# Attention and feed-forward on eight cores: value matmuls one item later, bulk loads spread over later heads, a slot of its own for the second head

**Trace summary.** One profiled execution on the slowest core, in us unless ns is written; L12 is line 12 of the kernel. 1 busy time (PEld: TensorE's weight loads), 2 busy tenths in 40 slices (PEclk: granted clock), 3 DMA queues, 4 the chain that ended last, 5 costly groups with the idle time before them and its releaser, 6 DMA issues.

```text
span 3724.6 us, 48213 instructions; the slowest of 8 cores (3699.1 to 3724.6 us)
## 1 busy us (share of the span) xinstructions
PE 3571.5 (96%) x17015; PEld 1650.7 (44%) x17360; DVE 1012.6 (27%) x1509; ACT 1016.1 (27%) x1733; POOL 258.0 (7%) x342
## 2 busy tenths in 40 slices
PE   7997999999998899999999999999999999999998
PEld 3443444444443344444444444444444444444443
DVE  0056778777875532000000000052200000000005
ACT  2402777777776321110101010001111010101000
POOL 1001011111111210000000000000000000000000
PEclk9998999999999999999999999999999999999999
DMA  9524112221222454443444344544443444344452
GB/s 170 120 51 88 26 36 39 45 44 30 45 28 61 123 120 75 80 79 72 87 91 78 71 78 79 93 124 78 80 75 73 79 91 85 74 79 79 73 89 82
DMA packets 87234, 286.22 MB, mean 77 GB/s; under 512 B 25952, under 2 KB 46688, under 8 KB 61664
## 3 DMA queue, kind: packets, MB, share of 16 engines
q0 software_dynamic: 40096, 227.03, 33.5%
q1 hardware_dynamic: 46912, 56.09, 5.8%
HBM read 454.73 MB, written 29.49 MB: 130 GB/s over the span
## 4 chain that ended last, share of the span: by engine, by line
PE 89%; DMA 6%; issue 2%; DVE 2%; ACT 1%; POOL 0%; SPq 0%; DVEq 0%; ACTq 0%; POOLq 0%
PE ps L404 47%; PE ps L371 6%; PE ps L377 6%; PE ps L242 5%; PE ps L274 5%; PE ps L260 5%; PE ps L226 4%; PE ps L424 3%; PE ps L313 3%; PE ps L415 3%; DMA rs<-yst 2%; PE ps L290 1%; DMA vec_scr<-rc 1%; DMA K_scr<-kst 1%; ACT yst L597 1%
## 5 line engine op out<-in xcount | busy, mean ns | idle before, releaser
L404 PE MATMUL ps<-b_buf,wring 128*128 128x512 bf16 x4014 | 880.1, 379 | 4.3
L404 PE MATMUL ps<-a_buf,wring 128*128 128x512 bf16 x4014 | 880.1, 379 | 4.3
L620 ACT ACTIVATE PT<-ps 128x512 bf16<-128x512 f32 (+1 forms) x1152 | 625.9, 590 | 374.4 <-PE ps L274 209.3
L475 DVE TENSOR_REDUCE Mcols<-ps 128x1 f32<-128x1024 f32 (+3 forms) x640 | 665.0, 1084 | 133.7 <-PE ps L242 127.8
L404 PEld LDWEIGHTS ps<-a_buf,wring 128*128 128x128 bf16 x4096 | 400.8, 98 | 483.3
L404 PEld LDWEIGHTS ps<-b_buf,wring 128*128 128x128 bf16 x4096 | 400.8, 98 | 483.3
L560 DVE SCALAR_TENSOR_TENSOR silu_t<-ps,w3s_bc 128x512 f32<-128x512 f32 x32 | 20.5, 683 | 1876.3 <-PE ps L415 1874.4
L260 PE MATMUL ps<-PT,V_sb 128*128 128x512 bf16 (+3 forms) x1243 | 416.6, 352 | 32.1 <-ACT yst L597 29.0
L274 PE MATMUL ps<-Qh,Kh 128*128 128x512 bf16 (+3 forms) x1251 | 427.5, 353 | 20.0 <-DMA Qh<-Mst 7.1
L242 PE MATMUL ps<-Kh,Qh 128*128 128x512 bf16 (+3 forms) x1324 | 356.7, 344 | 27.7 <-DVE Mcols L475 14.7
L665 ACT ACTIVATE a_buf<-ps,scales 128x512 bf16<-128x512 f32 x128 | 88.0, 687 | 796.1 <-PE ps L404 796.1
(11 more groups left out here) (75 smaller groups left out, 1494.1 us busy)
## 6 DMA issues: line engine op xcount, KB each, us to landing
wring<-h1t POOLq DMA_DIRECT2D x64, 1024.0 KB, 8.8
wring<-h2t POOLq DMA_DIRECT2D x64, 1024.0 KB, 8.8
wring<-w12t POOLq DMA_DIRECT2D x32, 1024.0 KB, 8.9
b_buf<-w3t POOLq DMA_DIRECT2D x12, 1024.0 KB, 25.2
K_scr<-kst SPq DMA_DIRECT2D x8, 1024.0 KB, 10.7
Kh<-K_scr POOLq DMA_DIRECT2D x16, 512.0 KB, 5.0
Kh<-krows POOLq DMA_DIRECT2D x16, 512.0 KB, 7.6
rb<-vec_scr SPq DMA_DIRECT2D x64, 128.0 KB, 4.6
```

The costliest lines, as they stand in the source:

```text
L404: mm = e.matmul(bank(k % 8), wring[n % NRING][:, c, :], src, start=(c == 0), stop=(c == 31))
L475: e.reduce_max(Mcols[:, j, ch:ch + 1], psum[0:128, 512 * b0:512 * b0 + width], axis=AX.X).then_inc(S["p1mx"], 1)
L620: e.activation(PT[idx % NPT][:, 0:width], bank(idx % 3, n=width), ACT.Exp).then_inc(S["ex"], 1)
```

**Starting point.**

| | before |
|---|---|
| time, median of 3 (lowest, highest) | 3727.91 us (3708.37, 4070.75) |
| the profiled execution | 3726.44 us |
| its span, slowest core | 3724.6 us |
| PE (TensorE) busy | 3571.5 us, 96% |
| DVE (VectorE) busy | 1012.6 us, 27% |
| ACT (ScalarE) busy | 1016.1 us, 27% |
| POOL (GpSimd) busy | 258.0 us, 7% |
| the chain that ended last | PE 89%, DMA 6%, issue 2%, DVE 2%, ACT 1% |

**Computes.**

```python
# x: [4, 4096, 1024]; 16 heads of 64; hidden size 4096
q, k, v = split(x @ W_attn + b_attn)
att = (q @ k.T) / sqrt(64) / temperature + slope[h] * (pos_k - pos_q)   # causal
y = softmax(att) @ v
x = layernorm(x + y @ W_proj + b_proj)
h = silu(x @ w1.T * w1_s) * (x @ w2.T * w2_s)
h = gelu(h @ h1.T * h1_s)
h = gelu(h @ h2.T * h2_s)
out = layernorm(x + h @ w3.T * w3_s)
```

**Patch.** The value matmul of the first item of each group of 512 queries is issued one item later, together with that of the next item. Head 1 gets a slot of its own, in the place of the projection weights, and is loaded right after head 0; the other three slots rotate among heads 2 to 15. The later heads' slots, the projection weights (in four parts, in heads 3 to 6) and the first three ring buffers (in heads 7 to 9) are issued between the scalings of the outputs. The row maxima of head 0 begin two value groups sooner and end three sooner. In the last head the reciprocals have other places, the row of sums of its first group is fetched before the broadcast of the group ahead, and the first three bias adds stand ahead of the last scalings.

```diff
--- before.py
+++ after.py
@@ -20,7 +20,7 @@
 NEG = -1.0e30
 NEG_ROW = -1.0e9
 NSLOT = 3
-SLOT_AT = (68, 44, 56, 32)
+SLOT_AT = (68, 96, 56, 32, 44)
 NRING = 3
 NPT = 6
 DMA = 16
@@ -35,7 +35,8 @@
 
 def _slot(h):
 
-    return (0, 1) if h == 0 else (1 + (h - 1) % NSLOT, (h - 1) // NSLOT + 1)
+
+    return (h, 1) if h < 2 else (2 + (h - 2) % NSLOT, (h - 2) // NSLOT + 1)
 
 
 def _maxima_jobs():
@@ -89,7 +90,13 @@
 
 def _jobs_after(v):
 
-    return [n for n in range(N1) if (14 + 6 * n // 5 if n < N1 - 1 else VGROUPS - 1) == v]
+    return [n for n in range(N1) if (12 + 10 * n // 9 if n < N1 - 1 else VGROUPS - 4) == v]
+
+
+def _values_at(i):
+
+
+    return [(n, (n + 3 + P2[n][1]) // N2) for n in range(N2) if (n + 3 + P2[n][1]) % N2 == i]
 
 
 
@@ -105,7 +112,7 @@
     "zl0", "zl1", "zl2", "xbd", "pj", "za", "st", "ln", "x2d", "x2b", "tr", "fm", "xs0", "xs1", "xs2",
     "w3sl", "g1mm", "g2mm", "sil", "glu", "hmm", "gel", "w3mm", "sc3", "za2", "st2",
     "lnd", "ob", "out0", "out1", "out2", "sx0", "sx1", "sx2",
-] + [f"lx{j}" for j in range(8)] + [f"lw{n}" for n in range(6)] + [f"sl{i}" for i in range(NSLOT + 1)] \
+] + [f"lx{j}" for j in range(8)] + [f"lw{n}" for n in range(6)] + [f"sl{i}" for i in range(NSLOT + 2)] \
   + [f"wr{i}" for i in range(NRING)] + [f"wq{c}" for c in range(8)]
 
 
@@ -282,7 +289,7 @@
         def project(tt):
             e.wait_ge(S["yn"], 4 * (H - 1) + tt // 4 + 1)
             if tt == 0:
-                e.wait_ge(S["wpl"], DMA)
+                e.wait_ge(S["wpl"], 4 * DMA)
             for nh in range(2):
                 if tt >= 1:
                     e.wait_ge(S["za"], 2 * (tt - 1) + nh + 1)
@@ -329,10 +336,9 @@
                     project(tt)
                     if tt >= 2:
                         transposes(tt - 2)
-                if i >= 3:
-                    values(h, i - 3)
-                elif h >= 1:
-                    values(h - 1, N2 - 3 + i)
+                for n, back in _values_at(i):
+                    if h >= back:
+                        values(h - back, n)
         values(H - 1, N2 - 3)
         values(H - 1, N2 - 2)
         values(H - 1, N2 - 1)
@@ -519,12 +525,13 @@
                 row_max(0, n)
         for h in range(H):
             for i in range(N2):
-                late = 9 if h == H - 1 else 15
-                if i == late and h >= 1:
+                if i == 15 and 1 <= h < H - 1:
                     recip(4 * h - 1)
                 for J in range(3):
-                    if i == P2END[J] + late:
+                    if i == P2END[J] + 15 and h < H - 1:
                         recip(4 * h + J)
+                if h == H - 1 and i in (10, 15, 25, 50):
+                    recip(4 * h - 1 + (10, 15, 25, 50).index(i))
                 if h + 1 < H:
                     for n in _jobs_at(i):
                         row_max(h + 1, n)
@@ -693,7 +700,7 @@
 
         def load_head(h):
             s = _slot(h)[0]
-            if h > NSLOT:
+            if h >= NSLOT + 2:
                 e.wait_ge(S["p2mm"], N2 * (h - NSLOT + 1))
             rows = slice(64 * (h % 2), 64 * (h % 2) + 64)
             e.dma_start(out=Kh[s][0:64, :], in_=K_scr[h // 2, rows, :]).then_inc(S[f"sl{s}"], DMA)
@@ -707,8 +714,8 @@
             e.wait_ge(S[f"rb{n % 2}"], DMA * (n // 2 + 1))
             if n >= 1:
                 e.wait_ge(S["yn"], n)
-            if n >= 4 * H - 3:
-                e.wait_ge(S["xbd"], 3 * (n - 4 * H + 4))
+            if n >= 4 * H - 5:
+                e.wait_ge(S["xbd"], 3 * max(n - 4 * H + 4, 1))
             e.tensor_tensor(y_n[rows, h // 2, cols], yst[n % 3][rows, :], rb[n % 2][rows, :], ALU.mult).then_inc(S["yn"], 1)
 
         def load_ring(n):
@@ -718,6 +725,11 @@
                 src = src.rearrange("q a c m -> q (a c) m")
             e.dma_start(out=wring[n % NRING][:], in_=src).then_inc(S[f"wr{n % NRING}"], DMA)
 
+        def load_proj(i):
+            if i == 0:
+                e.wait_ge(S["p2mm"], N2 * 2)
+            e.dma_start(out=Wp_sb[:, 2 * i:2 * i + 2, :], in_=wpt[:, 2 * i:2 * i + 2, :]).then_inc(S["wpl"], DMA)
+
         def ring_free(n):
 
             p, m = divmod(n, 80)
@@ -729,32 +741,31 @@
         for i in range(2):
             e.wait_ge(S[f"stK{i}"], DMA * (len(BLOCKS) // 2))
         load_head(0)
-        e.dma_start(out=Wp_sb[:], in_=wpt[:]).then_inc(S["wpl"], DMA)
+        load_head(1)
         e.wait_ge(S["a_vv"], VGROUPS)
-        for h in range(1, NSLOT + 1):
-            load_head(h)
-        for n in range(NRING):
-            load_ring(n)
         for h in range(H - 1):
-            if h >= 2 and h + 2 < H:
-                load_head(h + 2)
             for n in range(max(4 * h - 1, 0), 4 * h + 3):
                 norm_y(n)
+                if n == 4 * h and h + 2 < H:
+                    load_head(h + 2)
+                if n == 4 * h + 1 and 3 <= h < 7:
+                    load_proj(h - 3)
+                if n == 4 * h + 1 and 7 <= h < 7 + NRING:
+                    load_ring(h - 7)
 
 
         def add_bias(tt):
             e.wait_ge(S[f"zl{tt % 3}"], DMA * (tt // 3 + 1))
-            e.wait_ge(S["yn"], 4 * H - 3 + min(tt // 3, 3))
+            e.wait_ge(S["yn"], 4 * H - 3 + min(tt // 3, 3) - (2 if tt < 3 else 0))
             e.tensor_tensor(zb[tt % 3][:], zb[tt % 3][:], bproj[:], ALU.add).then_inc(S["xbd"], 1)
 
         e.wait_ge(S["p2mm"], N2 * (H - 1))
         e.dma_start(out=bproj[:], in_=b_proj[None, :].broadcast_to([128, C])).then_inc(S["bpl"], DMA)
-        norm_y(4 * H - 5)
-        norm_y(4 * H - 4)
         e.wait_ge(S["bpl"], DMA)
         for tt in range(3):
             add_bias(tt)
-        norm_y(4 * H - 3)
+        for n in range(4 * H - 5, 4 * H - 2):
+            norm_y(n)
         for tt in range(3, 6):
             add_bias(tt)
         norm_y(4 * H - 2)
@@ -797,16 +808,22 @@
             e.dma_start(out=dst.rearrange("o p m -> p o m"), in_=kst[n % 2][:]).then_inc(S[f"stK{n % 2}"], DMA)
 
 
+        def sums_in(n):
+            row = 63 if n // 4 % 2 else 64
+            e.wait_ge(S["yev"], n + 1)
+            e.dma_start(out=rs[n % 2][:], in_=yst[n % 3][row:row + 1, :]).then_inc(S[f"rs{n % 2}"], DMA)
+
         def sums_out(n):
 
             h, J = divmod(n, 4)
             cols, rows = slice(512 * J, 512 * J + 512), slice(64 * (h % 2), 64 * (h % 2) + 64)
-            e.wait_ge(S["yev"], n + 1)
-            e.dma_start(out=rs[n % 2][:], in_=yst[n % 3][63 if h % 2 else 64:64 if h % 2 else 65, :])\
-                .then_inc(S[f"rs{n % 2}"], DMA)
+            if n != 4 * H - 4:
+                sums_in(n)
             e.wait_ge(S["rcp"], n + 1)
             e.dma_start(out=vec_scr[h, cols].rearrange("(p m) -> p m", m=4), in_=rc[n % 2][:])\
                 .then_inc(S[f"vw{n % 2}"], DMA)
+            if n == 4 * H - 5:
+                sums_in(n + 1)
             e.wait_ge(S[f"vw{n % 2}"], DMA * (n // 2 + 1))
             if n >= 2:
                 e.wait_ge(S["yn"], n - 1)
```

**Forecast.** TensorE, busy 96% of the span, was taken to set the end, so time returns only where it idles. The terms 18 + 20 + 9 = 47 us off 3727 gave 3680 us, range 3658 to 3702.

**Effect.** The kernel now needs 1.1% less time.

| | before | after |
|---|---|---|
| time, median of 11 | 3727.91 us | 3690.5 us |
| lowest of 11 | 3708.29 us | 3670.42 us |
| profiled execution, span of the slowest core | 3724.6 us | 3668.9 us |
| mean span of the eight cores in that profile | 3711.8 us | 3655.9 us |
| mean span of the eight cores, mean of the executions that the ratio counts | 3704.0 us (20) | 3663.5 us (7) |

The ratio of the times is 0.9894, with a 95% interval of 0.9871 to 0.9918: 39 us less, between 31 and 48. The profiled execution of the changed kernel was its fastest of 11, so the two profiles lie 56 us apart. The last row of the table is steadier than the slowest core: it falls by 40.6 us. Its value before comes from the executions of that kernel that ran beside the experiments.

A forecast was written before the change was run, and what follows sets the result against it.

The forecast's parts named there:

- The start: First 80 us of the attention heads: 19 us behind a steady stretch through bulk loads; nearly all comes back, 18 us.
- The delayed values: Eviction between groups of 512 queries: one more score item ahead of the first value matmul shortens the accumulator wait, 20 us.
- about three quarters of the wait go: Share of the 29.0 us accumulator wait, 56 waits of 0.52 us, that the extra score item and row maximum cover.
- The last head: Waits for the normalised output (8.4 us) and z (7.2 us) in the projection: 7 us back, plus 2 us for the clock.
- A rival in the forecast: Weight and ring loads in heads 3 to 9 slow the sums' transfers, costing more than is won: 3755 us; no chance given.

**Why the prediction was right, and where its terms were off.**

The forecast was 3680 us, from 3727, with a range of 3658 to 3702. Measured were 3690.5 us, ratio 0.9894 (0.9871 to 0.9918), 39 us less where 47 were forecast.

**The main cause.** Two parts carry the gain. The larger is the first value matmul of each group of 512 queries, issued one item later: alone on the kernel before it gave 28 us (ratio 0.9924), since TensorE no longer waits for the copy of the accumulator. The other is that the bulk loads left head 0: with slots (the SBUF places of a head's K and Q) and loads put back as before, head 0 took 69.1 us against 49.2. About half of these 19.9 us is lost again in later heads: with them put back the mean span of the eight cores, averaged here and below over all executions that the ratio counts, was 9.5 us longer (18.7 us in the profiles).

**The start, forecast at 18 us: right for head 0, too large for the whole.** It was argued that some 19 us were lost in the first 80 us of the heads, since 308 matmuls ran there and 405 in a steady stretch, and that small transfers queued beside the bulk, and the 7.7 us wait for head 1's slot, were the reason. (The argument counted the projection weights in that bulk. The trace has their load issued at 201.79 us, long before; what ran there were the slots of heads 1 to 3 and the ring buffers, 7.5 MB.) With head 1's slot of its own kept, and only the slots of heads 2 to 4 and the ring buffers loaded at the start, head 0 took 71.3 us. In place of the wait for the slot one of 17.8 us for VectorE stood. So the bulk was enough to cause the loss, and the slot alone won nothing beside it; whether the bulk could have been moved without the slot, no run shows. The Trainium skill, page "DMA: Bandwidth & Descriptors", section "Queues, rings and completion order", says that each DMA engine takes turns between the queues at packet granularity and finishes a packet before it switches. That fits 11.0 and 12.0 us for transfers of 2 KB in the kernel before at a DMA share of 1.0, against 1.9 and 1.4 us at their shortest; the turns themselves are in no row here.

**The delayed values, forecast at 20 us: the term was too small.** The step that failed is "about three quarters of the wait go". Practically the whole wait went: from 32 to 33 us on each core to 2.4 to 2.6 us, on core 3 from 63 waits to 4, and those four lie in the last head, where no row maxima fill the gap. The forecast also started from 29.0 us and left out 4.2 us of the same wait, which the list of that core puts down to the score matmuls, as some of its value matmuls have no record. Alone this part gave 25.3 us of mean span over all executions, 31.8 us in the profiles.

**The last head, forecast at 9 us: too large.** It went from 96.0 to 89.5 us, of which 2.6 us come with the delayed values alone. That leaves 3.9 us; with the order of the last head put back, it was 3.6 us longer on cores 0 to 3 and 6.9 us longer on all eight. Kernels with the same new order differ there by 4 us (88.3 to 92.4), so some gain is likely and its size is not shown. Over the cores the waits for the scaled output and for z fell from 10.3 us to 7.2 us together, not from 15.6: the 8.4 and 7.2 us that the forecast used were those of core 2, the largest of the eight cores for both.

**What the forecast left at nothing: the bulk in its new place.** A rival in the forecast named seven stalls of up to 11 us from the weight and ring loads in heads 3 to 9; the sum had nothing for them. The four parts of the projection weights cost nothing that can be seen: heads 3 to 6 took 50.1 to 50.8 us, heads 1 and 2 50.1 and 50.3. The three ring loads do cost: heads 7 to 9 took 53.0 us each, their neighbours 50.3 to 50.6, so 8 us in all. With the ring loads in heads 10 to 12 the first fell to 51.0 us, 6 us of these 8, and the second rose to 51.6. The chain of waits of core 3 in head 8 of the changed kernel shows one such place (start us, us, what), 4 us after the ring load was issued at 775.68 us:

```profile
779.88 4.16 DMA vec_scr<-rc
...
784.16 0.45 SPq L830
...
784.71 4.24 DMA Qh<-Mst
```

The write that takes 1.4 us at its shortest took 4.16 us, and the row of maxima of the next head is issued behind it on the same queue; TensorE then waits for that row. The place is an example and no proof: on the same core of the kernel before, with no ring load near, such writes of 680 to 860 us took 3.3 us in the median and up to 5.2. The proof is that the longer heads moved with the loads.

**The sum.** The mean span of the cores over all executions goes from 3704.0 us to 3678.7 with the delayed values alone, to 3672.9 with the new last head and the earlier row maxima of head 0 added, and to 3663.5 with the new slots and loads as well. The steps are 25.3, 5.8 and 9.5 us, 40.6 in all, where the forecast had 20, 9 (for the last head) and 18; each is good to a few us. So the delay gave more than forecast and the loads gave less, since they were charged nothing in their new place. That these errors partly cancel is luck: it is why the 47 forecast lie so near the 39 measured.

The same steps in the profiles are 31.8, 5.4 and 18.7 us, 55.9 in all. That is too much, because of the two executions that were profiled: the one of the kernel before lies 8 us above the mean of its executions, the one of the changed kernel, its fastest, 8 us below.

One overlap shows in the profiled heads. On the old loads the delayed values shortened heads 7 to 9 by 1.7 us each; on top of the new loads by nothing (52.7 us without the delay, 53.0 with it). TensorE's wait for the accumulator had hidden the late transfers: the waits for VectorE and for the row of maxima are 1.9 us without the delay and 10.0 us with it, as a mean of the cores. The timed ratios, 28 us alone and 27 us on top of the rest, are too wide to show it.

**What stays open.** Head 0 gave 19.9 us and only 4.2 of them went back in heads 7 to 9 of the profiles; where the rest of the way down to 9.5 us is lost in the other executions, no trace shows. In three of the seven executions of the changed kernel two cores took 18 to 28 us more than the next one (in one 3683.9 and 3686.9 us, the other six 3638.9 to 3660.4), and the slowest core sets the time. In one profile, of the variant with the old last head, a slow core waited 30 us for VectorE and the row of maxima and a quick one 9 us, with the same program. It is likely that the slowest core of a typical execution lost its time so; no profile of such an execution of the changed kernel was taken.

**What to carry to other kernels.**

Look for short waits that recur at every turn of a loop, and put one more independent piece of work ahead of the consumer: half a microsecond in 63 places was the largest item here, larger than every long stall. Keep bulk loads away from the time in which a chain of small transfers is on the path, and don't price them by the wait that names them: a load's delay shows up on the engine that waits for the small transfer, and in its whole queue. A wait that is taken away may have been cover for another, so sum the parts with the loads' new places in view. Where single executions scatter as much as a part is worth, compare the mean of all cores over many executions and not two profiles.

**What was not expected of the hardware.**

Transfers of 2 KB landed in 1.9 us (to VectorE) and 1.4 us (to scratch memory) at their shortest and in 11.0 to 14.3 us when bulk loads held the DMA engines at a share of about 1.0. With slots and ring buffers loaded together at the start, three of them in a row took 11.03, 11.88 and 14.28 us, 37 us, about as long as the 7.5 MB of the bulk took at some 205 GB/s.

The cores of one execution of the changed kernel differ by 30 to 50 us of span at the same program. The landing of the row of maxima has a median of 1.7 us on core 0 and 2.4 us on core 4 of the variant with the old last head, whose spans are 3654.7 and 3693.9 us.

TensorE's clock follows the stall. After it stopped, in the variant with the bulk at the start, the granted clock was 0.52 in the 10 us without a matmul, about its level of 1.2 GHz, 0.63 in the next 10 us and 1.00 after that, with 25 matmuls and then 56 in 10 us. The Trainium skill, page "TensorE: Matmul & The Clock Gate", section "Part 1: The HAM clock gate", puts it as "the default state is throttled, and activity releases the throttle"; the trace agrees. In the kernel before, the same dip stood at the start of the heads (0.87 over 80 us), and after the change the clock is 1.00 there.
